# Layer 2's spread queries moved to transfers, layer 3's product moved to VectorE, and expert tiles turned one tile earlier

### Which function is being tuned?

```python
# layer 2, attention-like part: every feature i attends to every feature j, token by token
scores_t = jnp.einsum('bti,btj->btij', Q_t, K_t)
probs_t = jax.nn.softmax(scores_t, axis=-1)
ctx_t = jnp.einsum('btij,btj->bti', probs_t, V_t)
return ctx_f + ctx_t
...
# layer 2, feed-forward part: top 2 of 8 experts, each token goes through one of them
y = jnp.where((i_max == i)[..., None], _expert_ffn(x, W1[i], W2[i], W3[i]), y)
# h = gelu(x @ w2 * (x @ w1)); h @ w3
...
# layer 3, attention-like part: a selective scan over the tokens, 16 states
dA = jnp.exp(dt_t[..., None] * A)
h = dA * h + (dt_t * u_t)[..., None] * B_t[:, None, :]
y = jnp.einsum('bdn,bn->bd', h, C_t)
```

### What does the change do?

Layer 2: `spread` is cleared once by GpSimd, and each batch's query rows are then put into it by 16 transfers from SBUF to SBUF that SyncE issues, each of 8 partitions with 2 x 128 elements. SyncE issues them for batch `b + 1` ahead of the stores of batch `b`. VectorE multiplies the query once more by its sign, which the mask did before. TensorE waits for all 16 transfers ahead of a batch's first product. GpSimd's multiplications are gone.

```diff
-            spread = [[s.sb(f"spread{p}{r}", [P, GRP, D]) for r in range(ROUNDS)] for p in range(2)]
+            spread = two("spread", [P, ROUNDS, GRP, D])
...
-                    sp.dma_start(hot[:], d["L2a_hot"]).then_inc(loaded, 16)
                     sp.dma_start(half[:], d["L2a_half"]).then_inc(loaded, 16)
+                    def place(b):
+                        sp.wait_ge(query_ready, b + 1)
+                        if b >= 2:
+                            sp.wait_ge(args_made, 2 * STEPS_B * (b - 1))
+                        else:
+                            sp.wait_ge(spread_clear, 2)
+                        for n in range(GRP):
+                            sp.dma_start(spread[b % 2][n:P:GRP, :, n, :], query[b % 2][n:P:GRP, :, :])\
+                                .then_inc(spread_in[b % 2], 16)
+
+                    place(0)
                     for b in range(B):
                         p, turn = b % 2, b // 2
+                        if b + 1 < B:
+                            place(b + 1)
                         for k in range(ROUNDS):
                             sp.wait_ge(taken, STEPS_B * b + 4 * k + 4)
                             for r in range(4):
...
                         if g == 0:
                             pe.wait_ge(keys_ready, b + 1)
-                            pe.wait_ge(spread_ready, 2 * b + k + 1)
+                            pe.wait_ge(spread_in[p], 16 * GRP * (b // 2 + 1))
...
-                                           spread[p][k][rows, QUAD * g:QUAD * (g + 1), :].rearrange("p a i -> p (a i)"),
+                                           spread[p][rows, k, QUAD * g:QUAD * (g + 1), :].rearrange("p a i -> p (a i)"),
...
                     double(0)
-                    pool.wait_ge(loaded, 80)
-                    for b in range(B):
-                        p = b % 2
-                        if b + 1 < B:
-                            double(b + 1)
-                        pool.wait_ge(query_ready, b + 1)
-                        for k in range(ROUNDS):
-                            if b >= 2:
-                                pool.wait_ge(args_made, 2 * (STEPS_B * (b - 2) + 4 * k + 4))
-                            pool.tensor_tensor(spread[p][k][:], over_mid(query[p][:, k, :], GRP), over_last(hot[:], D),
-                                               ALU.mult).then_inc(spread_ready, 1)
+                    for p in range(2):
+                        pool.memset(spread[p][:], 0.0).then_inc(spread_clear, 1)
+                    for b in range(1, B):
+                        double(b)
...
                         dve.tensor_tensor(keys[p][:], lin[p][:, :, 1, :], over_last(pick[p][:], D), ALU.subtract)\
                             .then_inc(keys_ready, 1)
-                        dve.tensor_scalar(query[p][:], lin[p][:, :, 0, :], half[:, 0:1], 0.0, ALU.mult, ALU.max)\
+                        if b >= 2:
+                            dve.wait_ge(spread_in[p], 16 * GRP * (b // 2))
+                        link(dve.tensor_scalar(query[p][:], lin[p][:, :, 0, :], half[:, 0:1], 0.0, ALU.mult, ALU.max))
+                        dve.tensor_scalar(query[p][:], query[p][:], half[:, 0:1], None, ALU.mult)\
                             .then_inc(query_ready, 1)
```

```diff
-        xT, left, prod, mid = (ring(n, shape, 2) for n, shape in (
-            ("xT", [P, P]), ("left", [P, BANK]), ("prod", [P, BANK]), ("mid", [P, BANK])))
+        xT = ring("xT", [P, P], 3)
+        left, prod, mid = (ring(n, [P, BANK], 2) for n in ("left", "prod", "mid"))
...
             @block.tensor
             def _(pe):
+                def turn(t):
+                    pe.wait_ge(x_in[t % SETS], 16 * (t // SETS) + 16)
+                    if t >= 2:
+                        pe.wait_ge(x_ready, t - 1)
+                    pe.transpose(turned[t % 2][:, 0:P], rows[t % SETS][:], core.ident[:]).then_inc(x_turned, 1)
+
                 def rise(t):
                     k = t % SETS
-                    pe.wait_ge(x_in[k], 16 * (t // SETS) + 16)
-                    if t >= 2:
-                        pe.wait_ge(x_ready, t - 1)
-                    pe.transpose(turned[t % 2][:, 0:P], rows[k][:], core.ident[:]).then_inc(x_turned, 1)
                     pe.wait_ge(w_in[k], 16 * (t // SETS) + 16)
                     pe.wait_ge(x_ready, t + 1)
                     if t >= 2:
                     for n, (up, up_made) in enumerate(((up1, up1_made), (up2, up2_made))):
                         for c in range(F1):
...
+                turn(0)
+                turn(1)
                 rise(0)
                 for t in range(TILES8):
                     if t + 1 < TILES8:
                         rise(t + 1)
+                    if t + 2 < TILES8:
+                        turn(t + 2)
                     fall(t)
...
                 def take(t):
                     dve.wait_ge(x_turned, t + 1)
-                    if t >= 2:
-                        dve.wait_ge(up2_made, t - 1)
-                    dve.tensor_copy(xT[t % 2][:], turned[t % 2][:, 0:P]).then_inc(x_ready, 1)
+                    if t >= 3:
+                        dve.wait_ge(up2_made, t - 2)
+                    dve.tensor_copy(xT[t % 3][:], turned[t % 2][:, 0:P]).then_inc(x_ready, 1)
...
                 take(0)
+                take(1)
                 for t in range(TILES8):
-                    if t + 1 < TILES8:
-                        take(t + 1)
                     dve.wait_ge(left_ready, t + 1)
                     dve.wait_ge(up2_made, t + 1)
                     if t >= 2:
                         dve.wait_ge(mid_ready, t - 1)
                     dve.tensor_tensor(prod[t % 2][:], left[t % 2][:], up2[t % 2][:], ALU.mult).then_inc(prod_ready, 1)
+                    if t + 2 < TILES8:
+                        take(t + 2)
                     if t:
                         take_out(t - 1)
                 take_out(TILES8 - 1)
```

```diff
-            @block.gpsimd
-            def _(pool):
-                def turn(n, p, first):
-                    turns = n // 2 if isinstance(n, int) else (n - p) // 2
-                    pool.wait_ge(bc_in[p], 32 * turns + 32)
-                    for c in range(CI):
-
-                        if not first:
-                            pool.wait_ge(scanned[c], n)
-                        pool.tensor_tensor(fed[c][:], dtu[:, c, :], bn[p][:], ALU.mult).then_inc(fed_ready[c], 1)
-
-                over_states(pool, turn)
-
...
                 def turn(n, p, first):
+                    turns = n // 2 if isinstance(n, int) else (n - p) // 2
+                    dve.wait_ge(bc_in[p], 32 * turns + 32)
                     for c in range(CI):
                         link = Link(dve, dve_step[c], n)
+                        dve.tensor_tensor(fed[c][:], dtu[:, c, :], bn[p][:], ALU.mult).then_inc(fed_ready[c], 1)
                         dve.wait_ge(decay_ready[c], n + 1)
 
                         link(dve.memset(decay[c][:].rearrange("p (b t) -> p b t", t=T)[:, :, 0:1], 0.0))
```

More of the change, by code:

```diff
@@ L2511, in l2_attention @@
             w, bias, bias_v = s.sb("w", [P, W6]), s.sb("bias", [P, W6]), s.sb("bias_v", [P, 1])
-            hot, half = s.sb("hot", [P, GRP]), s.sb("half", [P, 3])
+            half = s.sb("half", [P, 3])
             columns = s.sb("columns", [P, N // QUAD * (QUAD + 1) + 32])
@@ L2530, in l2_attention @@
             twice_ready = s.sem("twice_ready")
-            lin_made, lin_taken, keys_ready, query_ready, spread_ready = (s.sem(n) for n in (
-                "lin_made", "lin_taken", "keys_ready", "query_ready", "spread_ready"))
+            lin_made, lin_taken, keys_ready, query_ready = (s.sem(n) for n in (
+                "lin_made", "lin_taken", "keys_ready", "query_ready"))
+            spread_clear, spread_in = s.sem("spread_clear"), s.pair("spread_in")
             linf_made, linf_taken, f_low, f_exp = (s.sem(n) for n in ("linf_made", "linf_taken", "f_low", "f_exp"))
@@ L2611, in totals @@
                         mm.then_inc(sums_made, 1)
-                    pe.wait_ge(loaded, 80)
+                    pe.wait_ge(loaded, 64)
                     rounds(0)
@@ L2634, in _ @@
                     act.wait_ge(blank, 1)
-                    act.wait_ge(loaded, 80)
+                    act.wait_ge(loaded, 64)
                     for g in range(4):
@@ L2686, in _ @@
                     dve.memset(columns[:], 1.0).then_inc(blank, 1)
-                    dve.wait_ge(loaded, 80)
+                    dve.wait_ge(loaded, 64)
                     def rounds(b):
@@ L2929, in rise @@
                             at = (n * F1 + c) * P
-                            mm = pe.matmul(up[t % 2][:, c * P:(c + 1) * P], weights[k][:, at:at + P], xT[t % 2][:],
+                            mm = pe.matmul(up[t % 2][:, c * P:(c + 1) * P], weights[k][:, at:at + P], xT[t % 3][:],
                                            start=True, stop=True)
```

### What does the profiler show before the change?

The page is one execution under the profiler, slowest core; times in us unless marked ns, Lnnn a source line. Parts: engine busy times, 40 slices in busy tenths (PEclk is TensorE's granted clock), DMA queues, the critical chain, the costliest instruction groups (busy, mean ns, idle before and its releaser), DMA issues. The chain is left out here.

```text
span 4243.1 us, 92272 instructions
## 1 busy us (share of the span) xinstructions
PE 2675.7 (63%) x36266; PEld 1909.2 (45%) x36266; DVE 2362.1 (56%) x4353; ACT 1302.1 (31%) x2944; POOL 1071.3 (25%) x1934
## 2 busy tenths in 40 slices
PE   1374738898664999994189257778263155528785
PEld 1164426666432888883088132222251022217674
DVE  2444667787454555555422236665325899955553
ACT  2232313444341222221044135556123011114342
POOL 4020202222100444441222302222120265500310
PEclk9676769999887999997599678888586577757777
DMA  1240254554002000000098000001140122101100
GB/s 33 45 123 2 90 154 123 121 139 113 23 15 77 0 0 0 0 0 3 25 303 288 27 14 16 18 17 19 66 157 6 61 93 85 79 9 38 42 4 17
DMA packets 272049, 259.28 MB, mean 61 GB/s; under 512 B 127726, under 2 KB 231094, under 8 KB 267430
## 3 DMA queue, kind: packets, MB, share of 16 engines
q1 hardware_dynamic: 263398, 238.84, 19.4%
q0 software_dynamic: 8416, 17.25, 1.2%
HBM read 198.34 MB, written 57.68 MB: 60 GB/s over the span
## 5 line engine op out<-in xcount | busy, mean ns | idle before, releaser
L3248 PE MATMUL p_ms_py<-s_ms_state,ident_sb 128*128 128x512 f32 x256 | 186.5, 896 | 269.7 <-DVE s_ms_state L3229 269.7
L1939 PE MATMUL p_ls_pz<-s_ls_parts,s_ls_U 128*128 128x48 bf16 x7680 | 295.9, 184 | 3.6 <-DVE s_ls_parts L2090 3.6
L3185 POOL TENSOR_TENSOR s_ms_fed<-l3a_dtu,s_ms_bn 128x2048 f32<-128x2048 f32 x32 | 206.6, 6459 | 309.2 <-DMA s_ms_cn<-bc_scratch 177.8
L3226 DVE TENSOR_TENSOR_SCAN s_ms_state<-s_ms_decay,s_ms_fed 128x2048 f32<-128x2048 f32 x32 | 270.3, 8447 | 8.5 <-POOL s_ms_fed L3185 7.4
L2658 ACT ACTIVATE s_l2a_e<-p_l2a_pa 128x1024 f32<-128x1024 f32 x256 | 247.8, 1020 | 80.2 <-PE p_l2a_pa L2595 76.0
L1939 PEld LDWEIGHTS p_ls_pz<-s_ls_parts,s_ls_U 128*128 128x128 bf16 x7680 | 246.0, 96 | 10.2 <-DVE s_ls_parts L2090 4.4
L3248 PEld LDWEIGHTS p_ms_py<-s_ms_state,ident_sb 128*128 128x128 f32 x256 | 71.9, 295 | 385.0 <-DVE s_ms_state L3229 297.8
L2609 PE MATMUL p_l2a_pn<-s_l2a_e,s_l2a_columns 128*32 128x512 f32 x1024 | 159.3, 699 | 81.6 <-DVE s_l2a_sums L2740 80.3
L2062 DVE TENSOR_REDUCE s_ls_sums<-p_ls_pz 128x128 f32<-128x384 f32 (+1 forms) x256 | 116.8, 456 | 136.7 <-PE p_ls_pz L1939 136.3
L2680 POOL TENSOR_TENSOR s_l2a_spread<-s_l2a_query,s_l2a_hot 128x2048 f32<-128x2048 f32 x32 | 115.5, 3630 | 298.2 <-DVE s_l2a_query L2703 298.2
L2595 PE MATMUL p_l2a_pa<-s_l2a_spread,s_l2a_keys 32*128 32x512 f32 x1024 | 183.9, 715 | 3.9 <-ACT s_l2a_e L2658 2.9
(11 more groups left out here) (816 smaller groups left out, 6694.5 us busy)
## 6 DMA issues: line engine op xcount, KB each, us to landing
s_e_weights<-L1f_experts SPq DMA_DIRECT2D x96, 514.0 KB, 5.1
s_e_weights<-L2f_experts SPq DMA_DIRECT2D x23, 768.0 KB, 4.4
s_ms_bn<-bc_scratch SPq DMA_DIRECT2D x16, 1024.0 KB, 4.4
s_ms_cn<-bc_scratch SPq DMA_DIRECT2D x16, 1024.0 KB, 6.5
rel_scratch<-s_pos_padded SPq DMA_DIRECT2D x16, 516.0 KB, 4.9
s_l0a_pos<-rel_scratch SPq DMA_DIRECT2D x16, 512.0 KB, 5.0
qk_scratch<-s_dp_qk SPq DMA_DIRECT2D x16, 512.0 KB, 2.9
s_dm_near<-qk_scratch SPq DMA_DIRECT2D x16, 512.0 KB, 4.7
```

What stands on the lines that cost most here:

```text
L1939: mm = pe.matmul(pz[l][q][:, c * 3 * B:(c + 1) * 3 * B], w(c), x, start=False, stop=(i == len(terms) - 1), skip_group_check=True)
L3185: pool.tensor_tensor(fed[c][:], dtu[:, c, :], bn[p][:], ALU.mult).then_inc(fed_ready[c], 1)
L3226: dve.tensor_tensor_scan(state[c][:], decay[c][:], fed[c][:], 0.0, ALU.mult, ALU.add)\
L3248: mm = pe.matmul(py[c][:, part], core.ident[:], state[c][:, part], start=first, stop=True, skip_group_check=True)
```

### What were the times without the change?

| what | value |
|---|---|
| median time, 3 runs | 4259.9 us |
| the profiled execution's own time | 4244.89 us |
| its span in the trace | 4243.1 us |
| PE busy | 2675.7 us (63%) |
| DVE busy | 2362.1 us (56%) |
| ACT busy | 1302.1 us (31%) |
| POOL busy | 1071.3 us (25%) |
| granted TensorE clock, mean | 0.798 |
| layer 2's attention, from one batch's spreading (2658.32 us) to the next one's (2685.81 us) | 27.49 us |

### Did it help?

New time over old: 0.9681, so faster.

The kernel with the change took 4124.36 us, the median of 4 runs (4116.47 to 4131.35); the kernel before, counting one run more than the table ahead, 4260.9 us (4253.88 to 4264.28). The ratio is 0.9681, with a 95% interval of 0.9659 to 0.9703: 136.5 us, or 3.2%, faster.

A forecast was written before the change was run, and what follows sets the result against it. The prediction took layer 3's scan as bound by VectorE together with GpSimd, and layer 2 as losing time to the same engines. It summed 58 + 45 + 7 = 110 us saved to 4150 us, range 4090 to 4200 us.

The forecast's parts named there:

- Layer 3, predicted 58 us: Layer 3's scan: with GpSimd's multiplication on VectorE, a turn costs 9.1 us instead of about 11.0; about 58 us over 32 turns.
- Layer 2, predicted 45 us: Layer 2's attention: a batch falls from about 27.5 to 23–24.5 us; some 55 us saved, less about 10 at the start.
- a stall removed: Layer 2: VectorE hardly moves while GpSimd spreads, and TensorE waits 5.35 us; without this a batch takes 19 to 20 us.
- SyncE's 16 issues per batch: Layer 2: 16 more issues of about 0.6 us, 9.6 us per batch, in a loop with stores, fetch and TensorE's wait.
- The experts, predicted 7 us: Expert tiles: earlier turning shortens two waits, about 7 us saved over 23 tiles.
- most of the 0.43 us: Expert tiles: the early turning removes most of the 0.43 us ahead of the first product.
- some of the wait for the activation: Expert tiles: the early turning also removes some of the wait for the activation; no separate size given.
- The way to the other side: Layer 2: issues of 1.5 us or more push SyncE's loop past 37 us per batch; kernel about 4350 us; slower by over 0.2%: 0.05.

### Why was the prediction right, and where its sizes were off?

The main cause of the 136.5 us is that a GpSimd multiplication out of SBUF and a VectorE operation with two SBUF operands shut each other out, and the change takes GpSimd's multiplications away from VectorE's side. The two stages where they met gave 59.9 us (layer 3) and 49.5 us (layer 2), each changed alone; the other 20.8 us are the experts'.

For layer 3 the exclusion was shown by putting a multiplication back. With one on GpSimd in every turn, into a tile that nothing reads, the changed kernel took 4255.12 us, 130.8 us more: in 30 of the 32 turns a VectorE instruction that did not depend on it took 4.30 us longer. That is more than the 59.9 us that the change won there, because the change pays for the freed scans with 73 us of multiplications on VectorE. For layer 2 it rests on the traces: VectorE's first operation on `f` took 2.81 us in the 15 batches in which GpSimd spread beside it, 0.35 us in the last, which has no spreading, and 0.35 us in all of them after the change; TensorE's wait for VectorE's copy fell with it from 80.3 to 6.0 us. The Trainium skill says so too, in "SBUF — State Buffer", section "Who interferes with whom": a VectorE instruction with two SBUF inputs contends with a GpSimd instruction that reads SBUF, the contention is an exclusive lock, and the order of issue decides who blocks. The traces agree: the VectorE product that had started first kept its 2.29 us, and the next VectorE instruction, started behind GpSimd's, took 6.59 us.

Layer 3, predicted 58 us from a turn of 9.1 us. Right in mechanism and size: a turn takes 9.04 us, the stage is 62 us shorter in the trace, and with this part alone the kernel was 59.9 us faster. (32 turns that fall from 11.0 to 9.1 us make 61 us and not 58.) The one undisturbed scan at the end of the trace before, 4.42 us beside 8.57 us for the others, gave the size of it.

Layer 2, predicted 45 us: a stall removed, and about half of the gain given back to SyncE's 16 issues per batch, 23 to 24.5 us per batch. Right in both halves: a batch takes 23.65 us, and with this part alone the kernel was 49.5 us faster. The issues take 0.645 us each where 0.6 us was assumed, and TensorE then waits 2.2 us per batch and 9.6 us at the start. The first product starts 1.18 us after the last issue, so no transfers had piled up behind the issues, and halving SyncE's issues took the wait away: with 8 of the 16 on GpSimd's queue a batch took 20.8 us, and the kernel 4080.77 us, 43.6 us less than with the change. So a stage that could have gained over 90 us gained 50. That 23.65 us lies in the middle of the predicted range is partly luck. The prediction put a batch without the stall at 19 to 20 us and added some 4 us for the issues, without saying which part of their 9.6 us TensorE would have to wait for; the run with two queues puts the first at about 20.8 us and the second at 2.9 us.

The experts, predicted 7 us. This is the term that was mis-sized: with this part alone the kernel was 20.8 us faster, and a tile fell from 4.03 to 3.26 us, 0.77 us where the prediction counted 0.3 us. The prediction said "most of the 0.43 us" ahead of the first product and "some of the wait for the activation", and then put less than the first of these alone, 23 x 0.43 = 10 us, in the sum. It left out the turning itself: its 0.27 us stood in TensorE's chain between `down` and the next first product, and with the wait of 0.43 us it made 0.71 us from the turning to that product (3149.14 to 3149.85 us). All of that is gone. The other 0.07 us lie between the starts of the two `up` products, 0.96 us before and 0.89 us after. The wait for the activation gave nothing: `down` starts 1.37 us behind the second `up` product before (3146.78 to 3148.15 us) and after (3054.31 to 3055.68 us), and the turning now lies inside that gap.

The sum was 110 us, 4150 us, and 136.5 us, 4124.36 us, were measured. Of the 26 us between, the experts make 11 to 14 us and layers 2 and 3 together some 6 to 10 us; the rest is within the uncertainty of the times. The way to the other side that the prediction named, issues of 1.5 us each, did not come about; an issue took 0.645 us.

### What carries over to other kernels?

A wide elementwise operation on GpSimd is not free time beside VectorE: look for VectorE instructions of one shape and two SBUF operands with two durations, and see whether GpSimd runs in the longer ones. If it does, the work may cost less on VectorE itself, 2.29 us here against 4.30 us of standstill. Where transfers replace an engine's work, count the issues on their queue and find what they stand in a loop with; 16 small issues of 0.645 us were worth splitting over two queues. When an instruction is moved into a gap, its own time goes out of the chain too, not only the wait behind it.

### What did the runs show of the hardware?

GpSimd's clearing of `spread`, two memsets in 6.95 us, ran at the same time as VectorE's memset of `columns`, which took 2.22 us as it did before without it: the timeline after the change shows them together.

```profile
2518.84 6.95 POOL L2685 MEMSET s_l2a_spread<- 128x4096 f32 x2
2518.96 2.22 DVE L2692 MEMSET s_l2a_columns<- 128x2592 f32 x1 [2.24 <-PEq L59]
```

So it is not any work of the two engines that collides. A VectorE operation with one SBUF operand was not held up even by GpSimd's multiplication: in the kernel before, the reduction just ahead of the two operations on `f` ran beside the spreading (2658.76 us, with the spreading from 2658.32 us on) and took 0.28 us in every batch, with the spreading beside it in 15 of the 16, as it does after the change without GpSimd.

```profile
L2718 DVE TENSOR_REDUCE s_l2a_fsum<-s_l2a_f x16: 276/277/280, 2548.0 to 2963.8; 128x1 f32<-128x128 f32 x16
```

And where GpSimd issued eight transfers per batch, in 4.41 us beside VectorE's operations, it did not hold VectorE up in the way its multiplication had: in that run the two operations on `f`, which had taken 2.81 and 3.58 us before, took 0.35 and 0.29 us while the issues ran.
